# Stack rows interleaved over partitions, a GpSimd fill in place of constant rows, eight key loads per half, and evidence scores as three products

## The chip, the cores and the metric

The kernel runs on one core of one Trainium2 chip. The metric is the device time of the whole program in microseconds, the median of the runs shown.

## The reference, cut to what matters

Four conditioned blocks run one after another on x [2048 x 256] with a context of 1601 rows. Three of them hold multi-head attention with 16 heads of 16 (five attentions in all), the third block has one attention over all 256 features, called the evidence, and a mixture of three experts behind it.

```python
# five times: self (L0, rotary), cross (L0, rotary), cross (L1), self (L3), cross (L3, masked)
scores = einsum('bqhd,bkhd->bhqk', q, k) / sqrt(16)
w = softmax(scores); out = einsum('bhqk,bkhd->bqhd', w, v)
# L2, once
q = nx @ Wq; k = ctx @ Wk; v = ctx @ Wv
evidence = softmax(q @ k.T * 256 ** -0.5) @ v
combined = concat([nx, evidence, anchor])       # then router, three experts, gate
```

## The kernel before, in words

The program is a row of phases, each an engine block that all engines leave together. Each attention has five: `norm_phase`, `projection_phase`, `attention_phase`, `output_phase` and, in three places, a feed-forward or expert phase behind.

**Operands of the score products.** A query or key value is held as a sum of two parts in fp32r (a high part and the rest). A head pair's stack is 128 partitions: the half e = 0 in partitions 0 to 63, e = 1 in 64 to 127, one head in each. In a half the 64 rows were three blocks of 16 contiguous rows (the three products of parts, L32 and L33: query parts 0, 0, 1 with key parts 0, 1, 0), a mask row at 48, rows of zeros, and two last rows (62, 63) that hold one in the keys and minus the row maximum, in two parts, in the queries. `kst` holds the keys of all heads, `qst` a ring of three units of 512 queries.

**projection_phase (L454).** It has 16 feature jobs: per half of the features (f) first the key chunks, then the four query chunks, 512 columns wide (with 1601 keys the fourth key chunk is 65 wide). A job runs: TensorE product (L519) into one of four PSUM banks; take_feature (L534: VectorE at L550, or with rotary ScalarE at L546, then TensorE L511 and VectorE L563 to L573); `first_part` on ScalarE (L605, the cast L610); `leave_rest` on VectorE (L580); and on SyncE the store of both parts, 512 KB, to DRAM (L489). The parts have a ring of R = 4 slots: `first_part(f)` waits until the store of job f-4 has landed (L609), take_feature(f) waits for part work of job f-3 (L543, L544), and TensorE for take_feature of job i-4 (L515). GpSimd meanwhile sets both stacks to zero (L501), keys first. After the store of job 3 SyncE waits for these zeros and then sends six copies of constant rows (L441 to L451): per half the mask row (zeros, or the mask) and the two rows of ones for the keys, and a row of ones for the queries. ScalarE, after `first_part(NK + 3)`, which is job 7, waits for the stores of jobs 0 to 4 and the zeros, and then issues 6 loads of queries and 12 of keys of half f = 0 from its own queue (L621 to L626). The phase ends when all stores have landed (L495).

**attention_phase (L673).** SyncE loads the keys of f = 1 (12 DMAs, L734), queries of units 1 and 2, and then per unit U: `spread_max(U)`, which takes the row maxima to DRAM (L725) and back into the two last rows (L730), and the queries of unit U+2 (6 DMAs, L438). TensorE first waits for the constants (L804), then runs the pieces of the first unit for the row maxima (L764, L768; VectorE reduces them, L882) before the first scores (L781).

**evidence_phase (L1238).** Per tile t of 128 queries: `score(t)` is eight fp32 products (L1278: four banks, two halves of the features), then VectorE's maximum over 1601 keys (L1327), ScalarE's exp (L1353), VectorE's normalisation (L1333); from t = 5 on a quarter of the value products of an earlier chunk (`weigh`, L1302) stands between score(t) and the transposes of tile t-1 (L1289). An fp32 product shows as two matmul records in the trace.

**fold_phase (L1368).** Expert weights are cut into high and low parts by ScalarE (L1440) and VectorE (L1464); three cuts come first and two at the end, behind the router's softmax and 15 products (L1433).

Of the kernel before, what the change touches and what calls it, by code (L numbers as in the profile page):

```python
# [13 lines left out]
P = 128  # L14
T = 2048
# [16 lines left out]
Q_PART = (0, 0, 1)  # L32
K_PART = (0, 1, 0)  # L33
# [3 lines left out]
PAIR_ROWS = DH * len(Q_PART)  # L37
MASK_ROW = PAIR_ROWS
KROWS = HALF_ROWS
MAX_ROW = KROWS - PARTS  # L40
NCROWS = 1 + PARTS
# [3 lines left out]
KLOAD = 16 * 2 * HALVES * len(K_PART)  # L45
LOAD = 16 * HALVES * len(Q_PART)
TURN_AFTER = 3
NCONST = 16 * 3 * HALVES
CONST_AFTER = 3
# [370 lines left out]
def load_keys(m, sp, kst, f, nk, signal):  # L420

    for c, part in enumerate(K_PART):
        heads = m.k_parts[part, f * P:(f + 1) * P, 0:nk].rearrange("(g i e d) t -> e d g i t", d=DH, e=HALVES, i=HP)
        for e in range(HALVES):
            low = HALF_ROWS * e + DH * c
            for g in range(2):
                sp.dma_start(kst[low:low + DH, 2 * f + g, :, 0:nk].bitcast(F32), heads[e, :, g]).then_inc(signal.sem, 16)


def load_queries(m, sp, qst, u, signal):  # L430

    c, g = divmod(u, NG)
    for b, part in enumerate(Q_PART):
        heads = m.q_parts[part, g * HG * DH:(g + 1) * HG * DH, c * CH:(c + 1) * CH].rearrange(
            "(i e d) t -> e d i t", d=DH, e=HALVES)
        for e in range(HALVES):
            low = HALF_ROWS * e + DH * b
            sp.dma_start(qst[low:low + DH, u % QRING, :, :].bitcast(F32), heads[e]).then_inc(signal.sem, 16)  # L438


def load_constant_rows(nc, m, sp, kst, qst, nk, masked, signal):  # L441

    mask = m.mask_row if masked else m.const_rows
    for e in range(HALVES):
        low = HALF_ROWS * e
        one = m.const_rows[1:2, :]
        for dst, src in ((kst[low + MASK_ROW:low + MASK_ROW + 1, :, :, 0:nk], mask[0:1, 0:nk]),
                         (kst[low + MAX_ROW:low + KROWS, :, :, 0:nk], one[:, 0:nk]),
                         (qst[low + MASK_ROW:low + MASK_ROW + 1, :, :, :], one[:, 0:CH])):
            flat = dst.rearrange("r g i n -> r (g i) n")  # L450
            sp.dma_start(flat.bitcast(F32), src.unsqueeze(1).broadcast_to(flat.shape)).then_inc(signal.sem, 16)  # L451


def projection_phase(nc, m, nload, feature_jobs, token_jobs, rope, operands=None):  # L454
# [15 lines left out]
    with ExitStack() as ctx:  # L470
# [11 lines left out]
        stored = len(split) > 0  # L482

# [1450 lines left out]
```

## Time and profile before

| | us |
|---|---|
| median of 3 runs | 4701.75 (4701.28 to 4704.15) |
| the profiled execution's own time | 4704.45 |
| its span | 4702.6 |
| PE busy | 4271.7 (91%) |
| DVE busy | 3455.5 (73%) |
| ACT busy | 2813.6 (60%) |
| POOL busy | 244.8 (5%) |
| mean granted TensorE clock, share of full | 0.946 |

The profile is of one execution. PE is TensorE's matmul, PEld its weight load, DVE VectorE, ACT ScalarE, POOL GpSimd, SP SyncE; a trailing q (ACTq, SPq) marks the engine's queue, as where it issues a DMA. Busy shares are of the whole span; phases differ, so stretches are read one by one. The first and last microseconds of the phases that the change touches are the five projection phases with their norm (57.5 to 155.1, 914.4 to 997.3, 1739.9 to 1812.3, 3022.4 to 3108.2, 3873.8 to 3946.1), the evidence (2484.4 to 2723.6) and the fold (2723.6 to 2774.5).

### The profile page before, as it was taken

How to read it: one execution, taken by the hardware profiler on the slowest of the kernel's cores; microseconds unless marked ns; L12 is line 12 of the kernel's file. 1: busy time of each engine (PE TensorE's matmuls, PEld its weight loads, DVE VectorE, ACT ScalarE, POOL GpSimd, SP SyncE). 2: the span in 40 equal slices, each digit the busy share in tenths (PEclk: the TensorE clock that was granted, in tenths of full speed). 3: DMA queues.
4: the chain of work that ended last, by engine and by line, in shares of the span. 5: the costliest groups of instructions: out<-in, count | busy, mean ns of one | idle time of the engine just before them, and what ended most of it. 6: DMA issues, size and time to landing. Idle time of an engine off the chain costs nothing. (4 is left out here: it accounts for less than half of the span.)

```text
span 4702.6 us, 64190 instructions
## 1 busy us (share of the span) xinstructions
PE 4271.7 (91%) x24152; PEld 2081.8 (44%) x24152; DVE 3455.5 (73%) x6168; ACT 2813.6 (60%) x5356; POOL 244.8 (5%) x190
## 2 busy tenths in 40 slices
PE   5799999879999896999988999869999986999998
PEld 2333333434444473444444478723333343444447
DVE  4799999569999556999942224569999954999954
ACT  2377777627777642777752224317777761777764
POOL 2000000100000121000010000110000012000012
PEclk8799999979999997999998989979999996999999
DMA  5500000150000005000000010160000006000001
GB/s 162 94 12 12 8 12 9 37 110 12 16 12 12 22 25 105 16 12 12 12 11 30 0 36 1 37 113 12 8 12 12 9 28 120 12 12 12 15 5 38
DMA packets 80695, 145.03 MB, mean 31 GB/s; under 512 B 16721, under 2 KB 34706, under 8 KB 77983
## 3 DMA queue, kind: packets, MB, share of 16 engines
q1 hardware_dynamic: 72084, 121.49, 10.1%
q10 hardware_dynamic: 8302, 19.44, 2.7%
q8 instruction: 191, 3.13, 0.3%
q14 instruction: 118, 0.97, 0.1%
HBM read 96.61 MB, written 44.27 MB: 30 GB/s over the span
## 5 line engine op out<-in xcount | busy, mean ns | idle before, releaser
L882 DVE TENSOR_REDUCE at_mpart<-at_mxp 128x1 f32<-128x512 f32 x4352 | 2706.6, 682 | 232.1 <-PE at_mxp L764 218.9
L855 ACT ACTIVATE at_probs<-at_scores 128x512 f32<-128x512 f32 (+1 forms) x4377 | 2278.1, 607 | 613.3 <-PE at_scores L781 611.8
L781 PE MATMUL at_scores<-qst,kst 64*128 64x512 f32 (+1 forms) x4377 | 1594.9, 449 | 46.4 <-ACT at_probs L855 10.2
L764 PE MATMUL at_mxp<-kst,qst 62*128 62x512 f32 x4352 | 1372.2, 438 | 93.3 <-PEq L470 85.6
L781 PEld LDWEIGHTS at_scores<-qst,kst 64*128 64x128 f32 (+1 forms) x4377 | 717.7, 184 | 1379.1 <-ACT at_probs L855 1277.6
L792 PE MATMUL at_acc<-at_probs,at_vst 128*32 128x512 f32 (+1 forms) x9088 | 1214.4, 606 | 22.1 <-ACT at_probs L855 17.6
L764 PEld LDWEIGHTS at_mxp<-kst,qst 62*128 62x128 f32 x4352 | 723.2, 190 | 252.1 <-issue 96.7
L792 PEld LDWEIGHTS at_acc<-at_probs,at_vst 128*32 128x32 f32 (+1 forms) x9088 | 179.1, 108 | 327.0 <-ACT at_probs L855 220.1
L519 PE MATMUL pj_ps<-attn,w 128*128 128x512 f32 x256 | 126.4, 640 | 50.7 <-DVE attn L550 47.2
L1023 DVE RECIPROCAL op_rd<-op_po 128x16 f32<-128x16 f32 x80 | 18.7, 233 | 206.8 <-PE op_po L976 206.6
L1691 DVE TENSOR_TENSOR ex_hid_low<-ctxT,ex_hid_high 128x512 fp32r<-128x512 f32 x56 | 38.7, 691 | 139.6 <-ACT ex_hid_high L1626 139.6
L389 POOL TENSOR_SCALAR nm_xn<-x_sb,x_mean_var,nm_rstd 128x256 f32<-128x256 f32 x32 | 41.9, 1317 | 1870.3 <-DVE nm_rstd L370 1870.3
L1187 DVE TENSOR_TENSOR ff_hid_low<-ff_hid,ff_hid_high 128x512 fp32r<-128x512 f32 x64 | 47.5, 745 | 102.6 <-ACT ff_hid_high L1174 102.6
L610 ACT CAST pj_parts<-attn 128x512 fp32r<-128x512 f32 (+1 forms) x48 | 27.9, 587 | 158.3 <-issue 65.1
L1622 ACT ACTIVATE ctxT<-ex_pu,mod 128x512 f32<-128x512 f32 x56 | 38.5, 688 | 140.0 <-PE ex_pu L1585 121.7
L847 ACT COPY at_vst<-at_scores 128x256 f32<-128x256 f32 (+1 forms) x71 | 26.5, 373 | 154.1 <-PE at_scores L800 154.1
L1327 DVE TENSOR_REDUCE ev_mx<-ev_ps 128x1 f32<-128x1601 f32 x16 | 29.2, 1825 | 120.2 <-PE ev_ps L1278 120.2
L580 DVE TENSOR_TENSOR pj_parts<-attn,pj_parts 128x512 fp32r<-128x512 f32 (+1 forms) x48 | 30.9, 645 | 108.6 <-ACT pj_parts L610 108.4
L1167 ACT ACTIVATE ff_hid<-ff_pu,mod 128x512 f32<-128x512 f32 x64 | 44.2, 690 | 103.8 <-PE ff_pu L1126 103.8
L1278 PE MATMUL ev_ps<-k2T,q2T 128*128 128x512 f32 (+1 forms) x256 | 100.8, 550 | 4.6 <-ACT ev_probs L1353 3.8
L519 PEld LDWEIGHTS pj_ps<-attn,w 128*128 128x128 f32 x256 | 52.0, 207 | 116.0 <-issue 61.8
L1353 ACT ACTIVATE ev_probs<-ev_ps,ev_nb 128x1601 f32<-128x1601 f32 x16 | 25.5, 1597 | 121.9 <-DVE ev_nb L1329 121.9
(221 smaller groups left out, 3876.8 us busy)
## 6 DMA issues: line engine op xcount, KB each, us to landing
qst<-q_parts SPq DMA_DIRECT2D x450, 64.0 KB, 2.3
q_parts<-pj_parts SPq DMA_DIRECT2D x40, 512.0 KB, 6.2
k_parts<-pj_parts SPq DMA_DIRECT2D x34, 512.0 KB, 4.8
kst<-k_parts ACTq DMA_DIRECT2D x36, 200.1 KB, 12.1
kst<-k_parts SPq DMA_DIRECT2D x36, 200.1 KB, 11.4
kst<-k_parts ACTq DMA_DIRECT2D x24, 256.0 KB, 15.3
kst<-k_parts SPq DMA_DIRECT2D x24, 256.0 KB, 14.7
qst<-m_scratch SPq DMA_DIRECT2D x160, 8.0 KB
```

What stands on the lines that cost most here:

```text
L389: nc.gpsimd.tensor_scalar(xn[:, t, :], m.x[:, t, :], m.x_mean_var[:, t, 0:1], rstd[:, t:t + 1], ALU.subtract, ALU.mult).then_inc(s_np.sem, 1)
L519: last = pe.matmul(ps[:, i % 4, 0:n], w[k], x[k], start=(k == 0), stop=(k == KD - 1))
L764: last = pe.matmul(mxp[:, n % 4, 0:width], qst[rows, u % QRING, i, qt * P:(qt + 1) * P], kst[rows, g, i, key:key + width], start=True, sto ...
L781: return pe.matmul(score_bank(h)[0:r, :], kst[rows, U % NG, j // 2, s * P:s * P + r], qst[rows, U % QRING, j // 2, :], start=True, stop=True)
L792: last = pe.matmul(acc[32 * j:32 * j + 2 * DH, :], vst[0:r, s, g * HG + j, :], probs[0:r, G % 2, j, :], start=(s == 0), stop=(s == KT - 1))
L855: nc.scalar.activation(probs[0:r, G % 2, order[h], :], score_bank(h)[0:r, :], ACT.Exp, scale=1.0 / DH ** 0.5).then_inc(s_p.sem, 1)
L882: nc.vector.reduce_max(mpart[:, u % 2, e, i * QT + qt, part:part + 1], mxp[:, n % 4, 0:whole[part][1]], AX).then_inc(s_mt.sem, 1)
L1167: nc.scalar.activation(hid[:, i % RG, :], pu[:, i % RU, :], ACT.Gelu, bias=cols(m.mod, b1_col + f)).then_inc(s_g.sem, 1)
L1187: nc.vector.tensor_tensor(hr[1][:, i % RG, :], hid[:, i % RG, :], hr[0][:, i % RG, :].bitcast(F32), ALU.subtract).then_inc(s_hl.sem, 1)
L1278: last = pe.matmul(ps[:, b, 0:n], qT[:, k, t * P:(t + 1) * P], kT[:, k, b * CH:b * CH + n], start=(k == 0), stop=(k == KD - 1))
L1622: nc.scalar.activation(hid[:, :], pu[:, i % RU, :], ACT.Silu, bias=cols(m.mod, bias)).then_inc(s_g.sem, 1)
L1691: nc.vector.tensor_tensor(h2[1][:, i % RG, :], hid[:, :], h2[0][:, i % RG, :].bitcast(F32), ALU.subtract).then_inc(s_hl.sem, 1)
```

## The change

- **Row order.** In each half rows 0 to 31 alternate between block 0 (even) and block 1 (odd); block 2's 16 rows stand in rows 32 to 61, two used and two unused in every four. The parts of blocks 1 and 2 change places. The mask row is 34, the maxima stay in rows 62 and 63.
- **Loads.** Keys of a half f: 8 DMAs, not 12, each with all four heads of a row group: four DMAs of 16 rows (every second partition, 512 KB with 2048 keys) and four of 8 rows (every fourth partition, 256 KB). Queries of a unit: 8 DMAs, not 6, with 16 and 8 rows likewise. The bytes are the same.
- **Fill.** GpSimd sets the query stack to 0.0 and then the key stack to 1.0; no constant rows are copied. Only the masked attention gets its mask rows and query ones, by 4 DMAs, and only there TensorE waits for them.
- **When ScalarE loads.** After the casts of jobs NK+1 to NK+4 (5 to 8) it issues two key loads each; ahead of the first pair it waits for the stores of jobs 0 to NK-1 and for the fill; behind the last it waits for job NK's store, then issues the mask rows, if any, and the 8 query loads.
- **Evidence.** Keys are kept as a high and a low fp32r part (ScalarE casts from PSUM, VectorE subtracts), the queries are cut per tile, one tile ahead, and a score is 24 fp32r products, not 8 in fp32; the last bank is 66 wide, not 65.
- **Fold.** One more expert matrix and gate2 have buffers of their own, so that four of the five cuts come ahead of the products, and the router's exp too. gate2's load moves from the evidence's SyncE queue to the fold's.

```diff
-Q_PART = (0, 0, 1)
-K_PART = (0, 1, 0)
+Q_PART = (0, 1, 0)
+K_PART = (0, 0, 1)
+MASK_ROW = 34
...
+def stack_rows(e):
+    low = HALF_ROWS * e
+    return ((0, 0, DH, slice(low, low + 2 * DH, 2)), (1, 0, DH, slice(low + 1, low + 2 * DH, 2)),
+            (2, 0, DH // 2, slice(low + 2 * DH, low + 2 * DH + 2 * DH - 3, 4)),
+            (2, DH // 2, DH, slice(low + 2 * DH + 1, low + 2 * DH + 2 * DH - 2, 4)))
+def load_keys(m, engine, kst, f, nk, signal, only=range(LOADS)):
+    for n in only:
+        e, (block, first, last, rows) = n % HALVES, stack_rows(n % HALVES)[n // HALVES]
+        heads = m.k_parts[K_PART[block], f * P:(f + 1) * P, 0:nk].rearrange("(q e d) t -> e d q t", d=DH, e=HALVES)
+        engine.dma_start(kst[rows, 2 * f:2 * f + 2, :, 0:nk].rearrange("r g i t -> r (g i) t").bitcast(F32),
+                         heads[e, first:last]).then_inc(signal.sem, 16)
...
-                if f == CONST_AFTER:
-                    sp.wait_ge(s_zero.sem, s_zero.at(2))
-                    load_constant_rows(nc, m, sp, kst, qst, nk, masked, m.sig["constants"])
...
-                for stack in operands[0:2]:
-                    nc.gpsimd.memset(stack[:, :, :, :].rearrange("p g i n -> p (g i n)").bitcast(F32), 0.0).then_inc(s_zero.sem, 1)
+                for stack, fill in ((operands[1], 0.0), (operands[0], 1.0)):
+                    nc.gpsimd.memset(stack[:, :, :, :].rearrange("p g i n -> p (g i n)").bitcast(F32), fill
+                                     ).then_inc(s_zero.sem, 1)
...
-                    if i - lag == NK + 3:
-                        for r in range(R):
-                            act.wait_ge(s_slot[r].sem, s_slot[r].at(16 * len(range(r, NK + 1, R))))
-                        act.wait_ge(s_zero.sem, s_zero.at(2))
-                        load_queries(m, act, qst, 0, m.sig["q_in0"])
-                        load_keys(m, act, kst, 0, nk, m.sig["k_in0"])
+                    early = i - lag - (NK + 1)
+                    if 0 <= early < 4:
+                        if early == 0:
+                            stored_until(NK - 1)
+                            act.wait_ge(s_zero.sem, s_zero.at(2))
+                        load_keys(m, act, kst, 0, nk, m.sig["k_in0"], range(2 * early, 2 * early + 2))
+                        if early == 3:
+                            stored_until(NK)
+                            if masked:
+                                load_mask(m, act, kst, qst, nk, m.sig["constants"])
+                            load_queries(m, act, qst, 0, m.sig["q_in0"])
...
-            pe.wait_ge(s_init.sem, s_init.at(NCONST))
+            if masked:
+                pe.wait_ge(s_init.sem, s_init.at(NCONST))
...
+    PASSES = ((0, 0), (0, 1), (1, 0))
-                    n = min(CH, NS2 - b * CH)
+                    n = min(CH, NS2 + NS2 % 2 - b * CH)
                     for k in range(KD):
-                        last = pe.matmul(ps[:, b, 0:n], qT[:, k, t * P:(t + 1) * P], kT[:, k, b * CH:b * CH + n],
+                        for x, y in PASSES:
+                            last = pe.matmul(ps[:, b, 0:n], q2[x][:, t % 2, k, :], k2[y][:, k, b * CH:b * CH + n],
...
-            for n in range(3):
+            for n in range(4):
                 cut(n)
```

## Rows read from the trace of the kernel before

**Rows 1.** The page, part 1: busy time, share of the span, instructions.

```profile
PE 4271.7 (91%) x24152; PEld 2081.8 (44%) x24152; DVE 3455.5 (73%) x6168; ACT 2813.6 (60%) x5356; POOL 244.8 (5%) x190
```

**Rows 2.** Busy time by stretch: the five projection phases, then the evidence.

```profile
core 0: us, PE busy (x) PEld busy (x) DVE busy (x) ACT busy (x) POOL busy (x), PEclk, DMA share, GB/s
57.50:155.10 97.60, 53.32 (x128) 25.74 (x128) 49.92 (x82) 21.59 (x37) 21.59 (x6) 0.75 0.63 160
914.40:997.30 82.90, 47.55 (x128) 23.90 (x128) 46.06 (x82) 21.14 (x38) 18.61 (x6) 0.77 0.64 165
1739.90:1812.30 72.40, 34.12 (x96) 18.15 (x96) 27.92 (x50) 13.64 (x22) 18.63 (x7) 0.72 0.66 164
3022.40:3108.20 85.80, 35.79 (x96) 18.77 (x96) 29.88 (x50) 14.41 (x22) 21.59 (x7) 0.72 0.66 158
3873.80:3946.10 72.30, 33.73 (x96) 17.77 (x96) 27.43 (x50) 12.90 (x22) 18.60 (x6) 0.72 0.67 164
2484.40:2723.60 239.20, 217.13 (x672) 109.42 (x672) 56.41 (x72) 56.94 (x97) 0.00 (x0) 0.95 0.05 15
```

**Rows 3.** Waits of ScalarE over the whole span: us in total, times, longest.

```profile
ACT pj_parts L610 <- issue: 65.1, 3, 25.1
ACT pj_parts L610 <- DMA k_parts<-pj_parts: 60.3, 13, 21.2
...
ACT attn L546 <- issue: 36.7, 2, 20.0
...
ACT pj_parts L610 <- DMA q_parts<-pj_parts: 27.0, 2, 16.4
```

**Rows 4.** ScalarE's timeline, fourth projection phase: start, length, instruction, idle before.

```profile
3048.31 0.62 ACT L610 CAST pj_parts<-attn 128x512 fp32r<-128x512 f32 x1 [1.09 <-DVE attn L550]
3065.58 2.69 ACTq L438 DMA_DIRECT2D qst<-q_parts  x6
3068.30 5.67 ACTq L427 DMA_DIRECT2D kst<-k_parts  x12
...
3099.17 0.62 ACT L610 CAST pj_parts<-attn 128x512 fp32r<-128x512 f32 x1 [21.18 <-DMA k_parts<-pj_parts]
...
3102.68 0.62 ACT L610 CAST pj_parts<-attn 128x512 fp32r<-128x512 f32 x1 [0.64 <-DMA k_parts<-pj_parts]
```

**Rows 5.** The timeline of SyncE in the same phase.

```profile
3049.71 1.14 SPq L451 DMA_DIRECT2D kst<-const_rows  x2
...
3075.44 4.14 SPq L489 DMA_DIRECT2D k_parts<-pj_parts  x4
```

**Rows 6.** The timeline of GpSimd in the same phase.

```profile
3047.03 2.65 POOL L501 MEMSET qst<- 128x3072 f32 x1
```

**Rows 7.** The same columns in the fourth phase: stores, then key loads, in flight.

```profile
3055.00:3060.00 5.00, 2.79 (x7) 0.95 (x5) 0.00 (x0) 0.00 (x0) 0.00 (x0) 1.00 1.02 365
3080.00:3085.00 5.00, 1.30 (x4) 0.23 (x2) 0.00 (x0) 0.00 (x0) 0.00 (x0) 1.00 1.03 113
```

**Rows 8.** TensorE's timeline in the evidence: an early score, then a late one.

```profile
2545.08 8.18 PE L1278 MATMUL ev_ps<-k2T,q2T 128*128 128x512 f32 x16
...
2560.23 5.71 PE L1278 MATMUL ev_ps<-k2T,q2T 128*128 128x512 f32 x16
2565.78 6.23 PE L1302 MATMUL ev_po<-ev_probsT,v_sb 128*128 128x512 f32 x14
```

**Rows 9.** The timeline of TensorE in the expert phase: fp32r products of 512 columns.

```profile
2782.04 0.39 PE L1585 MATMUL ex_pu<-ex_x_high,ew_w_high 128*128 128x512 f32 x1
2782.27 0.39 PE L1585 MATMUL ex_pu<-ex_x_high,ew_w_low 128*128 128x512 f32 x1
```

**Rows 10.** TensorE's timeline, second attention: four fp32r products of 66 columns.

```profile
1021.91 0.60 PE L768 MATMUL at_mxp<-kst,qst 62*128 62x66 f32 x4
```

**Rows 11.** The timeline of VectorE at the end of the fold.

```profile
2767.62 2.29 DVE L1464 TENSOR_TENSOR ew_w_low<-w_stage,ew_w_high 128x2048 fp32r<-128x2048 f32 x1 [0.91 <-ACT ew_w_high L1440]
```

**Rows 12.** Waits of SyncE's queue over the whole span.

```profile
SPq L725 <- DVE at_mparts L873: 2420.1, 80, 41.4
```

More of the change, by code:

```diff
@@ new lines, in load_keys, with load_queries @@
+def load_keys(m, engine, kst, f, nk, signal, only=range(LOADS)):
[4 more added lines that the diff above has]
+                         heads[e, first:last]).then_inc(signal.sem, 16)
+def load_queries(m, engine, qst, u, signal, only=range(LOADS)):
@@ L432, in load_queries @@
     c, g = divmod(u, NG)
-    for b, part in enumerate(Q_PART):
-        heads = m.q_parts[part, g * HG * DH:(g + 1) * HG * DH, c * CH:(c + 1) * CH].rearrange(
+    for n in only:
+        e, (block, first, last, rows) = n % HALVES, stack_rows(n % HALVES)[n // HALVES]
+        heads = m.q_parts[Q_PART[block], g * HG * DH:(g + 1) * HG * DH, c * CH:(c + 1) * CH].rearrange(
             "(i e d) t -> e d i t", d=DH, e=HALVES)
-        for e in range(HALVES):
-            low = HALF_ROWS * e + DH * b
-            sp.dma_start(qst[low:low + DH, u % QRING, :, :].bitcast(F32), heads[e]).then_inc(signal.sem, 16)
@@ L441, in load_constant_rows @@
-def load_constant_rows(nc, m, sp, kst, qst, nk, masked, signal):
-    mask = m.mask_row if masked else m.const_rows
-    for e in range(HALVES):
[L445 to L449, printed above, removed]
+        engine.dma_start(qst[rows, u % QRING, :, :].bitcast(F32), heads[e, first:last]).then_inc(signal.sem, 16)
@@ L482, in projection_phase @@
         stored = len(split) > 0
+        paired = [f for f in range(NF) if isinstance(feature_jobs[f][5], tuple)]
         @block.sync
@@ L535, in take_feature @@
             n, bias, _, kept = feature_jobs[f][2:6]
+            if f in paired:
+                high, low = kept
+                engine.wait_ge(s_p1.sem, s_p1.at(paired.index(f) + 1))
+                nc.vector.tensor_tensor(low, ps[:, f % 4, 0:n], high.bitcast(F32), ALU.subtract).then_inc(s_tk.sem, 1)
+                return
             dst = feat[:, f % R, 0:n] if kept is None else kept
@@ L610, in first_part, with stored_until @@
                 nc.scalar.copy(parts[:, f % R, 0, 0:n], final[:, f % R, 0:n]).then_inc(s_p1.sem, 1)
+            for i, f in enumerate(paired):
+                act.wait_ge(s_pr.sem, s_pr.at(f + 1))
+                nc.scalar.copy(feature_jobs[f][5][0], ps[:, f % 4, 0:feature_jobs[f][2]]).then_inc(s_p1.sem, 1)
             lag = 2 if rope else 0
             if stored:
-                kst, qst, nk = operands[0:3]
+                kst, qst, nk, masked = operands
                 NK = -(-nk // CH)
+            def stored_until(f):
+                for r in range(min(R, f + 1)):
+                    act.wait_ge(s_slot[r].sem, s_slot[r].at(16 * len(range(r, f + 1, R))))
             for i in range(NF + lag):
@@ L914, in attention_phase @@
         s.advance(len(stream))
-    s_init.advance(NCONST)
+    if masked:
+        s_init.advance(NCONST)
     s_ones.advance(1)
@@ L1378, in fold_phase @@
     KC = 2 * KD
-    a, b, gate1, gate2 = stage
-    cuts = [(gate1, gw1r), (gate2, gw2r)] + [((a, b, a)[e], [t[:, e] for t in w1r]) for e in range(NE)]
+    first, gate1 = stage
     with ExitStack() as ctx:
@@ L1389, in fold_phase @@
         ones = sb("ones", [P, P])
+        second = sb("second", [P, KC, RH])
+        gate2 = sb("gate2", [P, KD, D])
+        cuts = [(first, [t[:, 0] for t in w1r]), (gate1, gw1r), (gate2, gw2r), (second, [t[:, 1] for t in w1r]),
+                (first, [t[:, 2] for t in w1r])]
         logit = sb("logit", [P, NT, NE])
```

140 lines of the change are left out of this document (78 added, 62 removed).

## The prediction

> **What bounds the kernel now.** I read the page first. TensorE is busy 91% of the span [rows 1], which would leave little to gain, were it an even 91%. So I cut the span into phases, by where each line first and last runs, and asked for the busy time of each. In the five projection phases [rows 2] TensorE is busy 53.3 of 97.6, 47.6 of 82.9, 34.1 of 72.4, 35.8 of 85.8 and 33.7 of 72.3 us, the granted clock is only 0.72 to 0.77, VectorE is idle for half of the time or more, and the DMA share is 0.63 to 0.67. Something other than an engine's work sets their end. The evidence [rows 2] is the opposite, TensorE is busy 217.1 of 239.2 us there.
>
> ScalarE's waits say what it is. It stands 65.1 + 36.7 us on "issue" and 60.3 + 27.0 us on the landing of stores, all of it ahead of the projection's own instructions [rows 3]: 189.1 us over five phases, nearly all in two stalls per phase. The fourth phase shows both [rows 4]. After the cast of job 7 (3048.3) nothing comes until 3065.6: the copies of constant rows start at 3049.7, when the fill is done [rows 5, 6], and job 4's store is queued behind them. Then ScalarE itself issues 18 DMAs for 8.4 us. The second stall is 21.2 us, to 3099.2, on the store of job 8. That store was issued from 3075.4 on [rows 5], but at that time the key loads move only 113 GB/s with a DMA share of 1.03, where 365 GB/s flow with the same share when stores are in flight [rows 7]. A key load is 3072 KB, 3.15 MB, so it takes 28 us from 3068.3, to about 3096, and the store lands just behind it. The last cast is at 3102.7 and the phase ends at 3108.2, 5.5 us later [rows 2, 4].
>
> **Part 1, the projection phases, worked out on the fourth.** Durations come from the profiled execution, which took 4704.45 us, 2.7 above the median of 4701.75; I take differences from it and subtract them from the median.
>
> The constant rows go. The fill has the same two memsets, in other order, so it still ends at 3047.03 + 2.65 = 3049.7 [rows 6]. Jobs come every 1.72 us (cast 3048.3 is preceded by 1.09 idle and a cast of 0.62 [rows 4]), so job 5's cast ends at 3045.5, and ScalarE waits 4.2 us for the fill: a new wait, behind which stand the casts of jobs 6 on, and VectorE's work for them. Then four pairs of key loads, 8 x 0.47 us (5.67 / 12 [rows 4]), with three casts of 0.62 between, to 3055.4, and 8 query loads of 0.45 (2.69 / 6 [rows 4]) to 3059.0. So job 9 is free at 3059 in place of 3074.
>
> What is late next is the slot of job 10: it needs the store of job 6, issued about 3052 and caught among the key loads. Their rate with interleaved rows is not in the trace. From both sides: no faster than now, 113 GB/s, 28 us; or as fast as the stores, 365 GB/s, 8.6 us [rows 7]. I take twice today's rate, 226 GB/s and 14 us, nearer to the 113 row, because the rows still go to one half of the partitions and only spread twice as far in it. With the stores among them (0.52 MB at 365 is 1.4 us each, three of them) the loads are through at about 3068 and store 6 at 3066. Then casts 10 to 15 follow at today's catch-up pace of 1.2 us (3099.2 to 3102.7 in three steps [rows 4]), the last at 3072; 5.5 to the end, and 1.5 for products at the lower TensorE clock, since the mean is 0.72 in this phase [rows 2] and a stall remains: 3079. Before: 3108.2. Gain 29 us.
>
> The row that this turns on is the 113 GB/s [rows 7]. The Trainium skill has a reason for it ("SBUF — State Buffer", section "Door 1: The DMA port swizzle"): four neighbouring partitions share a DMA port, so 16 neighbours reach four ports, which it measured at 104 GB/s, and 32 reach eight, at 189. By that rule the new row order doubles the ports, and with its 189 the load would be 16.7 us and the sum below about 11 us less; the trace agrees with its first number, and no run here shows the second.
>
> The fourth phase's two stalls are 25.1 + 21.2 = 46.3 us, 29 is 0.63 of it. The other four hold 189.1 - 46.3 = 142.8 [rows 3]; at 0.63 that would be 89. I take 81: in the two rotary phases ScalarE also takes the features, so 16 issues hide less well, and the masked phase adds four copies of mask rows, 2.3 us at 0.57 us for a copy of a row (1.14 for two [rows 5]). **Sum of part 1: 110 us.** Bounds: at 113 GB/s store 6 lands at 3080, the phase ends at 3093, the gain is 15, a third of the stalls, 61 in all. At 365 GB/s nothing waits behind 3060, the end is 3072, the gain 36 or 0.78, 147 in all.
>
> **Part 2, loads inside the attention.** Queries cost 8 issues per unit, not 6: 0.9 us more on SyncE's queue, past which each spread of the maxima must go. It waits for VectorE's maxima for 2420.1 us over 80 units, 30 us each [rows 12], so the cover is large and I cost it at nothing; without that cover it would be 0.9 us a unit. The key loads of f = 1 fall from 12 to 8 issues, hidden behind the first unit's maxima, which VectorE bounds. TensorE's wait for constants was met before, as the phase begins after the stores.
>
> **Part 3, evidence.** A late score takes 5.55 us of TensorE (2560.23 to 2565.78 [rows 8]). New: 18 products of 512 columns every 0.23 us [rows 9] are 4.1, and 6 of 66 columns at 0.13 (0.53 for four, to the next instruction [rows 10]) are 0.8: 4.9. Sixteen tiles times 0.65 are 10.4, all on the path, since TensorE is busy nearly throughout. The query cuts run a tile ahead while both other engines wait for the score, except the first, which costs about 1 us. The casts of the keys run beside the projection's products. Bounds: the early scores, after idle time and at a lower clock, take 8.18 [rows 8], 2.5 more; if shorter scores brought all other eleven to that, the part would lose 17 us. I take +10, as the late tiles have no idle gap to lose the clock in. **Fold:** of the last two cuts on VectorE one (2.29 [rows 11]) moves ahead of the products: 2 us; gate2's later load has the router's products for cover, otherwise a few us.
>
> **Sum:** 110 + 10 + 2 = 122, so 4701.75 - 122 = 4580 us, 2.6% less.
>
> **Rivals.**
> *The rate of key loads does not change* (limited by something else than the row order). For it: the DMA share of 1.03 [rows 7], all engines already busy, whatever with. Against: the same share carries 365 with stores. Gain 61 + 12 = 73: 4629.
> *Hardly any stall remains.* Loads near 365 GB/s: 147 + 12 = 159, 4543. Against it: each 16-row load still covers a quarter of the partitions at most.
> *Fewer DMA engines, slower.* If a load whose rows stride over partitions is spread over fewer engines, its rate falls by 365 / 16 = 23 GB/s for each. The fourth phase ends where it does now if store 6 lands at 3095, 45 us for 3.15 MB, 70 GB/s, three engines: from there down the change loses. Two engines, 46 GB/s: 69 us, store 6 at 3121, end 3134, 26 later; scaled by 189.1 / 46.3 that is 106 slower, less 12: 4796. Against it: each load still has 16 or 8 separate rows. A rule of the Trainium skill ("DMA: Bandwidth & Descriptors", section "Why a DMA increments its semaphore by 16 and not by 1") says that a transfer runs on the largest number up to 16 that divides its slowest dimension on both sides. By it the 8-row loads, a third of the bytes, run on 8 engines, the others on 16, so it is not enough for this rival; no row here shows it.
>
> **How the numbers follow.** Forecast 0.74; rate unchanged 0.12; hardly any stall 0.07; fewer engines 0.04; gains eaten by waits not seen here, 0.03 (of which 0.02 within 0.2%, 0.01 slower). A measurement of this kernel can tell about 0.2% from no change. Faster 0.93, same 0.02, slower 0.05. The range goes from the best case to the unchanged rate, 4545 to 4630.
>
> **What would show it.** Right: no row for constant rows but two of mask rows; key-load stretches at 200 GB/s or more; the fourth phase near 57 us, not 86; ScalarE's waits on issue and stores down from 189 to some 80; a late score of 4.9 us; attention phases unchanged. Wrong: key loads still at 113 GB/s, or ScalarE's first key load held back by the store of job 3, or scores with a lower clock.

## The result, and the profile after

The changed kernel takes 4581.76 us (median of 4 runs, 4574.38 to 4587.82), the kernel before beside it 4702.25 (4701.28 to 4704.15). The ratio is 0.9743, 95% interval 0.9725 to 0.976: 2.6% less, where 4580 was forecast. Five more runs of the changed kernel, beside later experiments, gave 4584.11 (4579.1 to 4593.54). The profiled execution took 4574.38 us, its span is 4572.6, so it is the lowest of its four and 7 below their median; what that is made of is said below.

The page, part 1, answers to [rows 1]:

```profile
PE 4243.4 (93%) x24280; PEld 2095.5 (46%) x24280; DVE 3462.5 (76%) x6184; ACT 2823.8 (62%) x5380; POOL 245.6 (5%) x192
```

The engines do nearly the same work (TensorE 28 us less of it) in 130 us less. Busy time by stretch, the five projection phases and the evidence, answers to [rows 2]:

```profile
core 0: us, PE busy (x) PEld busy (x) DVE busy (x) ACT busy (x) POOL busy (x), PEclk, DMA share, GB/s
58.00:131.00 73.00, 50.70 (x128) 24.38 (x129) 49.75 (x81) 21.68 (x37) 21.87 (x7) 0.88 0.60 208
891.00:959.40 68.40, 46.26 (x128) 23.41 (x128) 45.88 (x81) 21.35 (x38) 18.78 (x7) 0.85 0.58 195
1697.00:1748.70 51.70, 31.39 (x96) 16.49 (x97) 28.04 (x50) 13.66 (x22) 18.78 (x7) 0.80 0.67 223
2948.40:3007.30 58.90, 35.73 (x97) 18.28 (x97) 30.11 (x50) 14.42 (x22) 21.78 (x7) 0.76 0.67 223
3778.50:3832.20 53.70, 32.90 (x98) 17.34 (x98) 27.77 (x50) 12.84 (x22) 18.95 (x7) 0.79 0.65 217
2422.60:2651.00 228.40, 205.43 (x800) 134.71 (x800) 63.03 (x88) 61.92 (x113) 0.01 (x1) 0.94 0.04 15
```

The phases were 97.6, 82.9, 72.4, 85.8 and 72.3 us, the evidence 239.2 [rows 2]. The phases' DMA share has hardly moved (0.58 to 0.67, it was 0.63 to 0.67), but the bytes per second have risen from some 160 to 195 to 223: the same time of the DMA engines carries more.

For all kernels of this study I measured two things from the trace in the same way: a projection phase from the first instruction of its norm to the first product for the maxima, and an attention phase from there to the first transpose of the output phase. In us:

| kernel | five projection phases | sum | five attention phases |
|---|---|---|---|
| before | 98.0, 83.3, 72.7, 86.1, 72.6 | 412.6 | 731.5, 598.1, 596.2, 731.3, 609.9 |
| after | 73.3, 68.7, 51.8, 59.0, 53.7 | 306.5 | 732.1, 596.5, 597.8, 737.0, 597.2 |

The span fell by 4702.6 - 4572.6 = 130.0. The projection phases gave 106.1, the evidence, from its first score to the fold's first product, 11.9 (241.2 to 229.3), the attention phases 6.4, and the rest (norm and projection of L2, fold, outputs, experts, feed-forward) 5.6 together.

Waits of ScalarE over the whole span, against [rows 3]:

```profile
ACT pj_parts L618 <- DMA q_parts<-pj_parts: 36.0, 13, 6.4
...
ACT pj_parts L618 <- DMA k_parts<-pj_parts: 21.1, 12, 9.2
ACT pj_parts L618 <- issue: 19.6, 7, 6.4
...
ACT attn L554 <- DMA q_parts<-pj_parts: 6.4, 1, 6.4
ACT attn L554 <- issue: 6.4, 1, 6.4
```

Together 89.5 us, where 189.1 stood. The longest single one is 9.2 us, where 25.1 stood. The fourth phase shows in ScalarE's timeline what is left of its two stalls [rows 4]:

```profile
2970.39 0.62 ACT L618 CAST pj_parts<-attn 128x512 fp32r<-128x512 f32 x1 [1.10 <-DVE attn L558]
2975.29 1.27 ACTq L433 DMA_DIRECT2D kst<-k_parts  x2
2976.96 0.62 ACT L618 CAST pj_parts<-attn 128x512 fp32r<-128x512 f32 x1 [5.95 <-issue]
...
2981.38 5.35 ACTq L444 DMA_DIRECT2D qst<-q_parts  x8
2986.83 0.62 ACT L618 CAST pj_parts<-attn 128x512 fp32r<-128x512 f32 x1 [6.38 <-issue]
2992.01 0.62 ACT L618 CAST pj_parts<-attn 128x512 fp32r<-128x512 f32 x1 [4.56 <-DMA q_parts<-pj_parts]
2995.64 0.62 ACT L618 CAST pj_parts<-attn 128x512 fp32r<-128x512 f32 x1 [3.01 <-DMA q_parts<-pj_parts]
...
3001.58 0.62 ACT L618 CAST pj_parts<-attn 128x512 fp32r<-128x512 f32 x1 [0.67 <-DMA k_parts<-pj_parts]
```

SyncE's and GpSimd's timelines of the same phase, for [rows 5, 6]:

```profile
2970.98 9.05 SPq L492 DMA_DIRECT2D q_parts<-pj_parts  x4
...
2961.43 13.75 POOL L503 MEMSET kst<- 128x16384 f32 x1
```

The fill ends at 2975.2 and the first key load goes out in that moment: the forecast new wait, 4.3 us after the cast of job 5 (2970.39 + 0.62 = 2971.0). The stores of jobs 4 to 7 start at 2971.0 with nothing ahead of them, and the last cast is at 3001.6, 5.7 us from the phase's end. One duration of the forecast was wrong: a query load costs ScalarE 5.35 / 8 = 0.67 us, not 0.45.

DMA in the same phase and, from 3010 on, with the key loads of the second half and, behind them in SyncE's queue, the query loads of units 1 and 2, for [rows 7]. The last two lines count the packets of 3022 to 3024 and of 3026 to 3028: a key load's packets are rows of 8 KB, a query load's of 2 KB.

```profile
2980.00:2985.00 5.00, 5.00 (x12) 1.90 (x10) 1.66 (x3) 0.45 (x1) 0.00 (x0) 1.00 1.00 214
...
3010.00:3015.00 5.00, 5.00 (x20) 2.76 (x19) 3.82 (x8) 1.12 (x3) 2.38 (x4) 0.89 1.01 211
3015.00:3020.00 5.00, 5.00 (x21) 2.94 (x20) 5.00 (x9) 1.12 (x3) 1.89 (x3) 1.00 1.01 205
...
3022.00:3024.00 2.00, 2.00 (x9) 1.25 (x9) 2.00 (x5) 0.37 (x1) 0.94 (x2) 1.00 0.53 217
3026.00:3028.00 2.00, 2.00 (x10) 1.22 (x9) 2.00 (x5) 0.37 (x1) 0.85 (x2) 1.00 0.45 155
...
DMA packets 68, 0.43 MB, mean 217 GB/s; under 512 B 15, under 2 KB 15, under 8 KB 15
...
DMA packets 232, 0.31 MB, mean 155 GB/s; under 512 B 81, under 2 KB 81, under 8 KB 232
```

The interleaved 16-row loads move 205 to 211 GB/s with a DMA share of 1.01, where 113 flowed [rows 7]. From 3022 to 3024 the 8-row key loads are alone but for small packets under 512 B (53 packets of 8 KB make the 0.43 MB): 217 GB/s at a share of 0.53, so they keep 8 of the 16 DMA engines busy. The rule of the Trainium skill ("DMA: Bandwidth & Descriptors", section "Why a DMA increments its semaphore by 16 and not by 1") on the divisor of the slowest dimension says the same, and the trace now agrees. The 155 GB/s of the last stretch are query loads only; no packet of 8 KB is left there.

TensorE's timeline in the evidence, the first and the last product of a late score, and what follows, for [rows 8]:

```profile
2494.70 0.47 PE L1309 MATMUL ev_ps<-k_high,ev_q_high 128*128 128x512 f32 x1
...
2499.45 0.28 PE L1309 MATMUL ev_ps<-k_high,ev_q_low 128*128 128x66 f32 x1
2499.56 6.26 PE L1334 MATMUL ev_po<-ev_probsT,v_sb 128*128 128x512 f32 x14
```

From 2494.70 to 2499.56 it is 4.86 us; the forecast was 4.9, the old score took 5.55. Ten of the sixteen scores are late ones like this. The other six, which run in part at the lower clock, took 46.8 us together and take 42.5, so they gained as well.

SyncE's wait for the maxima, for [rows 12]:

```profile
SPq L748 <- DVE at_mparts L897: 2205.2, 80, 41.0
```

It has shrunk by 215 us, nearly what the loads of a unit cost SyncE more: 8 of 0.67 for 6 of 0.46 (5.55 us for twelve before) are 2.6 us, and 208 for 80 units. The forecast had 0.9 a unit, for two more loads; the cover of 27.6 us a unit that is left makes that of no account. The attention phases didn't grow for it.

### The profile page after: what moved, and what is told of

It reads as the page before. It is cut to its first block and busy times, and to the rows that moved or that the text cites. A ratio compares the mean times of both kernels' runs of the same rounds, so it can differ in the third digit from the quotient of the medians.

```text
span 4572.6 us, 64606 instructions
## 1 busy us (share of the span) xinstructions
PE 4243.4 (93%) x24280; PEld 2095.5 (46%) x24280; DVE 3462.5 (76%) x6184; ACT 2823.8 (62%) x5380; POOL 245.6 (5%) x192
## 3 DMA queue, kind: packets, MB, share of 16 engines
q8 instruction: 192, 3.15, 0.3%
## 5 line engine op out<-in xcount | busy, mean ns | idle before, releaser
L787 PEld LDWEIGHTS at_mxp<-kst,qst 62*128 62x128 f32 x4352 | 723.0, 190 | 223.5 <-DVE at_mpart L906 79.7
L909 DVE TENSOR_REDUCE at_mpart<-at_mxp 128x4 f32<-128x264 f32 x192 | 77.9, 427 | 25.1 <-PE at_mxp L791 25.1
L791 PEld LDWEIGHTS at_mxp<-kst,qst 62*128 62x128 f32 x768 | 92.1, 191 | 9.4 <-DVE at_mpart L906 2.4
L879 ACT ACTIVATE at_probs<-at_mxp 128x512 f32<-128x512 f32 (+1 forms) x167 | 93.4, 756 | 4.4 <-PE at_mxp L804 4.3
L1039 ACT COPY op_aT<-op_pt 128x256 f32<-128x256 f32 x80 | 29.8, 373 | 103.2 <-PE op_pt L1009 103.2
L1334 PE MATMUL ev_po<-ev_probsT,v_sb 128*128 128x512 f32 (+1 forms) x208 | 92.4, 597 | 0.7 <-ACT ev_probsT L1385 0.7
L791 PE MATMUL at_mxp<-kst,qst 62*128 62x66 f32 x768 | 92.3, 265 | 0.0
```

What stands on the lines that cost most here:

```text
L787: last = pe.matmul(mxp[:, n % 4, 0:width], qst[rows, u % QRING, i, qt * P:(qt + 1) * P], kst[rows, g, i, key:key + width], start=True, sto ...
L791: last = pe.matmul(mxp[:, n % 4, t * rest:(t + 1) * rest], qst[rows, u % QRING, i, t * P:(t + 1) * P], kst[rows, g, i, rest_key:nk], start ...
L879: nc.scalar.activation(probs[0:r, G % 2, order[h], :], score_bank(h)[0:r, :], ACT.Exp, scale=1.0 / DH ** 0.5).then_inc(s_p.sem, 1)
L909: nc.vector.reduce_max(mpart[:, u % 2, e, i * QT:(i + 1) * QT, part], mxp[:, n % 4, 0:QT * rest].rearrange("p (t n) -> p t n", n=rest), AX ...
L1334: last = pe.matmul(po[:, k, :], m.v[0:r, kt, k * P:(k + 1) * P], probsT[0:r, c % 2, kt, :], start=(kt == 0), stop=(kt == NC2 - 1))
```

## The experiments

The forecast put 110 us on the projection phases without saying how they divide over three edits: interleaved rows (the rate), constant rows by GpSimd instead of DMA, and key loads issued in pairs from the cast of job NK+1 on instead of together after job NK+3. Nearly all runs take these one by one, from the changed kernel and from the kernel before. The medians of before beside the three sets of runs were 4699.2, 4698.7 and 4699.1.

**Blocks of 16 neighbours, six loads** (the changed kernel with the old rate):

```diff
-    return ((0, 0, DH, slice(low, low + 2 * DH, 2)), (1, 0, DH, slice(low + 1, low + 2 * DH, 2)),
-            (2, 0, DH // 2, slice(low + 2 * DH, low + 2 * DH + 2 * DH - 3, 4)),
-            (2, DH // 2, DH, slice(low + 2 * DH + 1, low + 2 * DH + 2 * DH - 2, 4)))
+    return ((0, 0, DH, slice(low, low + DH)), (1, 0, DH, slice(low + DH, low + 2 * DH)),
+            (2, 0, DH, slice(low + 2 * DH, low + 3 * DH)))
```

> The changed kernel with its rows in blocks of 16 neighbours and six loads per half of the keys and per unit of queries; the early issue, the filling by GpSimd and the evidence phase stay. Theory A (the spread sets the rate): key loads at about 110 GB/s, the half takes 28 us in place of 15, about 10 us more in each of five projection phases, 4630. Theory C (order of rows is nothing): 4580 or a little less, for two issues fewer.

Measured: 4638.44 us (4626.39 to 4643.73), 0.986 [0.9833, 0.9888]; projection phases 361.0. Key loads of the second half alone in flight, then ScalarE's timeline in the fourth phase:

```profile
3071.00:3076.00 5.00, 5.00 (x21) 3.02 (x21) 5.00 (x9) 1.12 (x3) 2.01 (x4) 1.00 1.06 116
```

```profile
3024.68 2.83 ACTq L443 DMA_DIRECT2D qst<-q_parts  x6
3027.60 0.62 ACT L617 CAST pj_parts<-attn 128x512 fp32r<-128x512 f32 x1 [2.44 <-DVE attn L557]
3051.48 0.62 ACT L617 CAST pj_parts<-attn 128x512 fp32r<-128x512 f32 x1 [23.26 <-DMA q_parts<-pj_parts]
```

The rate is back at 116 GB/s, the second stall is back with 23.3 us, and 54.5 us of the phases with it. This is also the forecast's rival "the rate does not change" built as a kernel: it was priced at 4629 and comes to 4638. The six query loads take 2.83 / 6 = 0.47 us each: the 0.67 belongs to the interleaved rows.

**Blocks, eight loads** (16, 16, 8 and 8 neighbours; the mask row is back at 48, the DRAM side of every load is that of the changed kernel):

```diff
+    return ((0, 0, DH, slice(low, low + DH)), (1, 0, DH, slice(low + DH, low + 2 * DH)),
+            (2, 0, DH // 2, slice(low + 2 * DH, low + 2 * DH + DH // 2)),
+            (2, DH // 2, DH, slice(low + 2 * DH + DH // 2, low + 3 * DH)))
```

> The changed kernel with the rows of a block next to each other again (16, 16, 8 and 8 neighbours, eight loads per half of the keys); all else of the change stays. Theory A, the spread over partitions sets the rate of a load: 16 neighbours move about 110 GB/s as in the kernel before, 8 neighbours about half of that, so the first half of the keys (3.1 MB) takes 35 to 40 us in place of 15, in every projection phase 15 to 20 us show, and the time is near 4670. Theory B, neighbours cost a rate of 110 GB/s whatever their number: 28 us for the half, near 4632. Theory C, the spread does not matter, the gain came from the earlier issue and the constant rows: 4582, with key-load stretches above 200 GB/s.

Measured: 4664.77 us (4660.24 to 4666.45), 0.9921 [0.9893, 0.9949]; projection phases 386.7, 80 more than in the changed kernel. In the second half's loads, the stretch of 16-row loads, then that of 8-row loads:

```profile
3093.00:3098.00 5.00, 5.00 (x21) 3.00 (x21) 5.00 (x9) 1.11 (x3) 1.90 (x3) 1.00 0.98 110
...
3107.00:3109.00 2.00, 2.00 (x8) 1.05 (x7) 2.00 (x4) 0.37 (x1) 0.88 (x2) 1.00 0.57 66
```

Theory A, the spread, holds with its numbers: 16 neighbours 110 GB/s, 8 neighbours 66, near half. 8 rows that are interleaved four apart move 217 on the same half of the DMA engines (the row at 3022 above). So in these loads neither the number of rows nor that of engines sets the rate, but over how many partitions they spread: 8 rows over 8 partitions 66 GB/s, 16 over 16 about 110, 16 over 32 about 208, 8 over some 30 also 217. The Trainium skill's rule on the ports ("SBUF — State Buffer", section "Door 1: The DMA port swizzle") gave the doubling and was low by up to a tenth, with 104 and 189.

**Constant rows back by DMA:**

```diff
+                if f == 3:
+                    kst, qst, nk, masked = operands
+                    sp.wait_ge(s_zero.sem, s_zero.at(2))
+                    load_constant_rows(nc, m, sp, kst, qst, nk, masked, m.sig["constants"])
...
-                for stack, fill in ((operands[1], 0.0), (operands[0], 1.0)):
+                for stack, fill in ((operands[1], 0.0), (operands[0], 0.0)):
```

> The changed kernel with the constant rows brought back by DMA on SyncE behind store 3, both stacks filled with zeros; order of rows, early issue and evidence stay. Theory A: the copies (broadcast onto one partition each) delay store 4 and what lies behind it on SyncE, and the stores' landing sets the casts and the early loads, so about 6 us show in each of five phases, 4612. Rival: they end beside other work and show 0 to 1 us a phase, 4582 to 4587.

Measured: 4649.2 us (4641.97 to 4652.01), 0.9884 [0.9859, 0.9909]; projection phases 381.8, 75.3 more. The expectation was much too small: 15 us a phase, not 6. SyncE's timeline, then ScalarE's, in the fourth phase:

```profile
3024.72 1.16 SPq L466 DMA_DIRECT2D kst<-const_rows  x2
...
3028.61 4.39 SPq L505 DMA_DIRECT2D q_parts<-pj_parts  x4
```

```profile
3024.80 1.60 ACTq L433 DMA_DIRECT2D kst<-k_parts  x2
...
3051.38 0.62 ACT L635 CAST pj_parts<-attn 128x512 fp32r<-128x512 f32 x1 [22.28 <-DMA q_parts<-pj_parts]
```

I had counted the issue of the copies, 3.9 us. What costs is what the stores behind them meet. The stores of jobs 4 to 7, which start at the fill's end less 4.2 us in the changed kernel, start at the fill's end plus 3.9 here, behind the copies and behind the first two pairs of key loads, the third going out beside them. Then a cast waits 22.3 us for a store. What the copies do by themselves can be read from the kernel before, where no key load was in flight yet. These are three stretches of its fourth phase, one ahead of the tail of job 4's store and two in it, then the packets of 3061 to 3063 and of 3064 to 3065, then a stretch of the run with copies that holds the end of its wait:

```profile
3058.00:3060.00 2.00, 0.00 (x0) 0.00 (x0) 0.00 (x0) 0.00 (x0) 0.00 (x0) 1.00 0.98 361
3060.00:3062.00 2.00, 0.00 (x0) 0.00 (x0) 0.00 (x0) 0.00 (x0) 0.00 (x0) 1.00 0.13 28
3062.00:3064.00 2.00, 0.00 (x0) 0.00 (x0) 0.00 (x0) 0.00 (x0) 0.00 (x0) 0.51 0.13 27
...
DMA packets 6, 0.05 MB, mean 25 GB/s; under 512 B 0, under 2 KB 0, under 8 KB 0
...
DMA packets 26, 0.05 MB, mean 51 GB/s; under 512 B 1, under 2 KB 1, under 8 KB 26
```

```profile
3050.00:3052.00 2.00, 0.00 (x0) 0.00 (x0) 0.00 (x0) 0.62 (x1) 0.00 (x0) 0.50 0.13 50
```

From 3060 on the DMA share is 0.13, which is 2 of 16 engines, at 28 GB/s, until ScalarE goes on at 3065.6: two engines keep all waiting for 5.6 us. The packet sizes say with what. A copied row is 8 KB, a store's row 2 KB. From 3061 to 3063 there are only packets of 8 KB, the copies, and from 3064 on only the store's, its share on these two engines, which had to stand behind the copies. A copy of the two maxima rows has a slowest dimension of 2, and by the rule of the divisor (the same section of "DMA: Bandwidth & Descriptors" of the Trainium skill) it runs on two engines; the trace agrees with the number two. From the fill's end to the landing of job 4's store it is 15.9 us in the kernel before. The run with copies ends its wait of 22.3 us in the same way, at a share of 0.13. A copy that is cut so that it uses more engines was not tried.

**All first loads late, as before:**

```diff
-                    early = i - lag - (NK + 1)
-                    if 0 <= early < 4:
...
+                    if i - lag == NK + 3:
+                        stored_until(NK)
...
+                        load_queries(m, act, qst, 0, m.sig["q_in0"])
+                        load_keys(m, act, kst, 0, nk, m.sig["k_in0"])
```

> The changed kernel with all first loads issued where they stood before, after the cast of job NK+3, queries ahead of keys; order of rows, filling by GpSimd and evidence stay. Theory A: the doubled rate was the main gain, the early issue is worth 2 to 4 us a phase: near 4597. Rival: the early issue was the main gain and its loss costs about 10 us in each of five phases: near 4632.

Measured: 4598.54 us (4586.12 to 4608.55), 0.9778 [0.9748, 0.9807]; projection phases 325.8, 19.3 more, 3.9 a phase. Theory A, with its number. (Against the second profile of the changed kernel, 312.0, it is 13.8 more.)

**Interleaved rows alone, on the kernel before** (its own blocks replaced by `stack_rows` and the eight loads; constant rows by DMA, late issue and the old evidence stay):

> The kernel before with the interleaved rows and eight loads as its only change; constant rows by DMA, late issue and the evidence phase stay as before. Theory as forecast (the rate of the key loads makes the second stall): the stall of some 21 us in a phase falls to about 7, 50 to 55 us in all, 4647. Theory after the run with constant rows by DMA (it lost 67 us, so those copies and the stores behind them hold the phase whatever the rate): 10 to 25 us, 4675 to 4690.

**Constant rows by GpSimd alone, on the kernel before:**

```diff
-                for stack in operands[0:2]:
+                for stack, fill in ((operands[1], 0.0), (operands[0], 1.0)):
...
-                if f == CONST_AFTER:
```

> The kernel before with the constant rows filled by GpSimd as its only change; blocks of 16 rows, 12 key loads, late issue and the evidence phase stay. If the copies cost as much in this kernel as in the changed one (75 us of its projection phases): near 4627. If the slow key loads then take their place as the bound, as the forecast had it: 20 to 40 us, 4660 to 4680.

Measured: rows alone 4676.67 us (4662.43 to 4687.09, 6 runs), 0.9959 [0.9942, 0.9977], projection phases 374.5 in the profiled run, its fastest; constants alone 4644.89 (4637.72 to 4663.12), 0.9896 [0.9872, 0.9921], projection phases 363.2. The two stalls of ScalarE in the fourth phase, first with rows alone, then with constants alone:

```profile
3058.51 1.14 ACT L619 CAST pj_parts<-attn 128x512 fp32r<-128x512 f32 x2 [27.57 <-issue]
...
3071.10 0.62 ACT L619 CAST pj_parts<-attn 128x512 fp32r<-128x512 f32 x1 [8.67 <-DMA k_parts<-pj_parts]
```

```profile
3028.97 1.14 ACT L602 CAST pj_parts<-attn 128x512 fp32r<-128x512 f32 x2 [10.03 <-issue]
...
3054.49 0.62 ACT L602 CAST pj_parts<-attn 128x512 fp32r<-128x512 f32 x1 [21.61 <-DMA k_parts<-pj_parts]
```

Before, the stalls were 25.1 and 21.2 us. The rows mend the second only (8.7) and make the first 2.4 worse, for 16 issues of 0.67; the fill mends the first only (10.0) and leaves the second. With both and the late issue (the run above) they are 12.1 and 9.0. This is the cleanest picture of the study.

How much each edit is worth by itself is less certain. In the phases of the profiled runs the two add up: 38.1 alone and 49.4 alone make 87.5, and both together give 412.6 - 325.8 = 86.8. By the medians of the times rows alone are worth 22 us (interval 11 to 27), constants alone 54, and both together (4699.2 - 4598.5, less 11 for the evidence) 89. The 38.1 lies outside the interval of its own medians, because the profiled run was the fastest of its six, 14 us below their median. So that the two add up is shown for one profile of each, not by the times. Of the expectations, the stall of rows alone fell as the forecast's theory said (to 8.7, about 7 expected), but the time did not: 4676.67, where that theory had 4647 and the other one 4675 to 4690. Constants alone came between its two (4627, and 4660 to 4680), with 4644.89.

The three edits side by side, by the sum of the projection phases:

| rows interleaved | constants by GpSimd | early issue | sum of phases | against before |
|---|---|---|---|---|
| no | no | no | 412.6 | |
| yes | no | no | 374.5 | -38.1 |
| no | yes | no | 363.2 | -49.4 |
| yes | yes | no | 325.8 | -86.8 |
| no | yes | yes | 361.0 | -51.6 |
| yes | no | yes | 381.8 | -30.8 |
| yes | yes | yes | 306.5 | -106.1 |

Each row is one profile, and the changed kernel's second profile has 312.0 for 306.5, so differences below some 6 us say nothing. The early issue with only one of the other two is worth nothing that can be told: 2.2 us less where the rows are slow (361.0 against 363.2, with 6 key loads against 12 besides), 7.3 more where the copies stand ahead of the stores (381.8 against 374.5). With both it is worth 19.3, or 13.8 by the second profile. The early issue without either was not built. My reading is that it brings key loads ahead of stores that a cast waits for, and that this pays only if they are short and the stores are already on their way.

The same table prices the copies twice. With the late issue, where no key load goes out until job 4's store has landed, they cost 49.4 us (412.6 - 363.2) and 48.7 (374.5 - 325.8). With the early issue they cost 75.3. So two thirds of the price are the copies themselves, and the key loads that meet the stores add the last third.

**The evidence alone, on the kernel before** (its evidence, fold and L2 projection replaced by those of the change):

> The kernel before with only the changed evidence and fold phases (three fp32r products, keys cut in the projection, later weight loads). Forecast: 10 us of the evidence and 2 of the fold, 4688 to 4690. Rival, from the profile of the changed kernel: 11.9 less in the evidence, 1.5 more in its projection phase, 0.7 less in the fold: 11 less, which this run can't tell from 12; a loss or nothing would say that the gain in the changed kernel came from its clock.

Measured: 4687.45 us (4677.83 to 4692.16, 7 runs), 0.9973 [0.9962, 0.9984]: 11.3 us less, near the 12 of the forecast. The gain is there without the other edits, so it does not come from what they do to the clock.

**Twelve key loads in place of eight** (rows interleaved, 16-row loads cut by heads):

```diff
+        if n < 2 * HALVES:
+            for g in range(2):
+                engine.dma_start(kst[rows, 2 * f + g, :, 0:nk].bitcast(F32),
+                                 heads[e, first:last, 2 * g:2 * g + 2]).then_inc(signal.sem, 16)
+            continue
```

> The changed kernel with its four 16-row key loads of a half cut in two (12 key loads as before, rows interleaved as in the change). If the number of issues counts, four more of 0.67 us on ScalarE ahead of the casts show in each of five phases: 13 us more, 4595. If the DMA engines bound the phase: nothing, 4582, and the part of the change that takes 8 loads for 12 is worth nothing by itself.

Measured: 4589.01 us (4575.66 to 4594.72), 0.9767 [0.9748, 0.9786]; projection phases 311.8. The changed kernel, profiled again, has 312.0 (next run). The time lies between the two expectations (4582 and 4595), the phases at the lower one. So 8 loads for 12 is worth nothing that these runs can measure, though ScalarE issues 2.6 us more in the fourth phase; there it waits 8.2 us for stores in place of 11.0.

**The changed kernel once more:**

> The changed kernel itself, once more, beside the next ones on the same chip: 4582, between 4574 and 4588 as its four runs so far; if the lower TensorE clock in a lead-in comes and goes by chance, single runs differ by some 10 us, and a profile shows which attention phase holds it.

Measured: 4584.11 us (4579.1 to 4593.54, 5 runs), 0.9761 [0.9738, 0.9783]; projection phases 312.0, of which the first has 77.2, and had 73.3.

**The fill in three pieces, first half of the keys first:**

```diff
-                for stack, fill in ((operands[1], 0.0), (operands[0], 1.0)):
+                for stack, fill in ((operands[0][:, 0:2], 1.0), (operands[1], 0.0), (operands[0][:, 2:4], 1.0)):
```

> The changed kernel with GpSimd's filling cut in three (first half of the keys' stack, queries' stack, second half), so that the first key load waits only for the first fill, some 9 us sooner. If ScalarE's wait for the fill (4.9 us in the fourth phase) delays the end: 2 us less in each of five phases, 4574. If the DMA engines bound the phase, or the loads then run into the stores of jobs 4 to 7, as they did with slow rows: nothing or a few us more, 4582 to 4587.

**The query loads on SyncE, behind the store of job NF-4:**

```diff
+                if f == NF - 4:
...
+                    load_queries(m, sp, qst, 0, m.sig["q_in0"])
```

> The changed kernel with the eight first query loads issued by SyncE behind the store of job NF-4, so that ScalarE has 5.4 us of issue less ahead of its late casts, and 0.4 MB go behind the stores that the casts wait for. If ScalarE's time counts there: 1 to 3 us less in each of five phases, 4572. If its casts wait for the stores anyway (the cast behind the issue waits another 4.6 us for a store in the fourth phase): 1 us or nothing, 4578 to 4582.

**Both of these:**

> Both of these together. If each takes away a wait that the other leaves: the sum, 4565. If the DMA engines set the end of the phase: about the better of the two, 4575 to 4582.

Measured: the fill in pieces 4579.2 us (4577.76 to 4591.15), phases 307.5; queries on SyncE 4600.52 (4595.86 to 4612.86), phases 326.6; both 4597.87 (4592.97 to 4599.95), phases 326.5. The first can't be told from the changed kernel's 4584.11 and lies between its two expectations. In its fourth phase the wait between the cast of job 5 and the first key load went from 4.3 us to 2.1 only, since a store is waited for there too, and the phase took 57.3 us where 59.0 and 58.7 stood. The second is a miss of mine in the other direction than expected, 16 us slower, and so is the third, for which I had 4565 to 4582. SyncE's timeline of the fourth phase says why:

```profile
3012.69 0.36 SPq L492 DMA_DIRECT2D q_parts<-pj_parts  x1
3013.24 5.42 SPq L444 DMA_DIRECT2D qst<-q_parts  x8
3018.70 1.88 SPq L492 DMA_DIRECT2D q_parts<-pj_parts  x3
```

The last three stores stand 5.4 us behind the loads' issue, and the phase ends when they have landed. In this phase it costs 2 us (61.0 for 59.0), in the other four 4.0 to 4.8. I had asked what the issue cost ScalarE and not what would stand behind it on SyncE. No version beat the changed kernel by what these runs can tell.

## Why the prediction was right, step by step

The mechanism held and so did the total, though that it came within 2 us of the median is in part luck: the terms that were priced gave 117 in the profiled pair and 122 was forecast, and by the second set of runs of the changed kernel (4699.09 - 4584.11) the gain is 115 and not 120.5. The terms came out as follows.

- **Part 1, 110 forecast, 106.1 in the profiled pair** (100.6 with the second profile of the changed kernel). The fourth phase was to be near 57 us and is 59.0. The rate was to be 226 GB/s and is 205 to 211. The wait for the fill was to be 4.2 and is 4.3. The two misses lie in the durations: interleaved query loads take 0.67 us to issue, not the 0.45 of the blocks, so that job 9 was free 11.5 us after the fill's end and not 9.3. ScalarE's waits are 89.5 us, not 80. Both err to the side of too much gain.
- **The bound "rate unchanged", 61 us of part 1,** has its own kernel (blocks, six loads): 51.6. The rate is thus worth 54.5, where 110 - 61 = 49 were put on it. The other bound, 147, was not reached.
- **What the forecast did not see** is how the rest divides. It wrote that the constant rows "go" and carried on with the timeline, which gave the right end. Asked for their price by themselves, I said 6 us a phase, and it is 15 with the early issue and 10 with the late one: their issue is the small part, their stay on two engines ahead of the stores the large one. The scaling from the fourth phase to the other four (0.57 instead of 0.63) gave 81 and 79.0 came.
- **Part 2, nothing:** the attention phases stayed, in every kernel, but for differences in the granted clock told of below.
- **Part 3, 10 forecast,** 11.9 in the profile, and 11.3 for the evidence with fold and L2 projection in a kernel of its own. The late score is 4.86 us. There are ten such, not eleven, and the early ones gained 4.3 us where the forecast gave them the same 0.65 each. The "first cut, about 1 us" is there or in the L2 projection, which grew by 1.5 (47.4 to 48.9). The fold gave 0.7 and not 2.
- **The rivals.** Fewer DMA engines: the 8-row loads do run on half of them, but at 217 GB/s, so the premise was right and the loss wasn't there. Hardly any stall left: refuted, 89.5 us remain.
- **A misreading that cost nothing:** VectorE is idle for half of the time or more only in the last three of the five projection phases; in the first two it is 49 and 44% [rows 2]. No term rests on it.
- **The sum:** 106.1 + 11.9 - 1.5 + 0.7 = 117.2 are the terms that were priced. The span fell by 130.0; 12.8 more lie in phases that the forecast priced at nothing. The medians fell by 4702.25 - 4581.76 = 120.5.

Of these 12.8 us, 6.4 lie in the output and feed-forward phases that the change doesn't touch (3.4 in the second output phase, 1.8 in the fifth, 1.3 in the last feed-forward phase, the others cancel) and 6.4 in the attention phases: 12.7 in the fifth (609.9 before, 597.2 after), less 5.7 in the fourth (731.3 and 737.0), in whose last 92 us the mean granted clock is 0.91 and was 0.98. The first 35 us of the fifth, before and after:

```profile
3946.00:3981.00 35.00, 34.57 (x85) 18.91 (x85) 20.16 (x33) 3.73 (x10) 10.80 (x11) 0.51 0.76 93
```

```profile
3832.00:3867.00 35.00, 34.04 (x121) 18.90 (x121) 31.83 (x55) 4.84 (x13) 12.87 (x14) 0.84 0.37 93
```

TensorE is busy throughout in both, but at a granted clock of 0.51, its lower level of 1.2 GHz, before, and of 0.84 after.

## What to carry to other kernels

A load onto a few neighbouring partitions is slow at a DMA share of 1.0: look at the GB/s of a stretch and not at the share, and spread the rows before you count issues. When a small DMA stands on a queue ahead of stores that someone waits for, price how long it stays on how few engines and what the stores then meet, not its issue; and when you move loads to an earlier place or another queue, do it last, since it pays only when they are short and nothing that is waited for stands behind them. Take edits one by one before you credit one of them: here the two that mattered each mended one stall of two, and the third was worth 14 to 19 us with both and nothing with one. And before you read a difference of some us between two profiles, take the same kernel twice.

## What the runs showed of the hardware that I had not expected

**A lead-in at the lower TensorE clock comes and goes.** With rows alone the second attention phase took 604.4 us, not 597 to 598; its first 35 us:

```profile
982.00:1017.00 35.00, 34.70 (x110) 19.42 (x109) 25.40 (x43) 4.84 (x13) 2.96 (x1) 0.70 0.36 93
```

The second, third and fifth attention phases have such a stretch each, 42 in the 14 profiles. In 30 of them the granted clock is 0.84 and the phase takes 596 to 599 us, but for one that has 600.6; in five it is 0.79 and the phase takes 599.5 to 600.5; in six it is 0.69 or 0.70, and it takes 604.0 to 604.4; in one it is 0.52, with 609.9. The six are the second phase twice (rows alone; blocks with eight loads), the third three times (blocks with six loads; late loads; the fill in pieces) and the fifth once (constant rows by DMA). The edits change only loads that run beside these stretches, and the edited kernels had the slow one in different phases. The first and the fourth phase have it too: in 4 of 28 cases the clock is 0.75 to 0.80 and the phase takes 735.9 to 737.1 us, else 730.5 to 734.8, but for the 737.0 told of above. One of the four is in the changed kernel's second profile, whose first had 0.94 in the same place, so an edit is not needed for it. Ahead of each TensorE stands idle for part of the projection phase, at 0.50 or 0.51 (the row at 3062 above), and how soon the clock comes back was not the same from one phase to the next. A slow one is 6 to 13 us of a single run, 0.1 to 0.3%. Why it comes in one phase and not in the other stays open.

**An issue costs by the form of its rows:** 0.67 us on average for an interleaved 16-row or 8-row load (0.58 to 0.69), 0.39 to 0.47 for neighbours (3.15 us for eight query loads in the blocks with eight loads).

**Two engines can hold up sixteen:** the tail of 5.6 us at a DMA share of 0.13 in the fourth phase of the kernel before, first with the copies' 8 KB packets and then with the store's own, and the end of the wait of 22.3 us in the run with copies. The tails of the other phases were not read.
